# The second-layer bias of a mixture-of-experts stage: a product of TensorE per tile, or a weighted copy added by VectorE

### What does this kernel compute?

```python
N, D, E, H = 6250, 256, 8, 1024
logits = x @ Wr + br
top_p, top_idx = top_k(softmax(logits), 2)
weights = top_p / top_p.sum(-1, keepdims=True)
xe = layernorm(x) * ln_g[e] + ln_b[e]            # for each expert e
h = gelu(xe @ W1[e] + b1[e])
y[e] = h @ W2[e] + b2[e]                         # b2: (8, 256)
x = x + sum over the two chosen e of weights[e] * y[e]
```

### What does the change do?

The selector product is gone from TensorE; the second layer's first product of a tile opens the bank instead. All 8 rows of `b2` are loaded once, repeated over the 128 partitions (1 MB written, in SyncE's queue, ahead of the loads of the tiles' rows). For each tile VectorE reads the expert's number into a register, multiplies that expert's bias row by the row weights into `wb` (two operations of 128x256), and the two operations that weighted the bank become weight-and-add. The building of the selector and of the three bf16 parts is dropped.

```diff
@@ layout
-        sel = inacc(EXPERTS * P // 2).bitcast(BF16).rearrange("p (e n) -> p e n", n=P)
+        wb = inacc(2 * D).rearrange("p (j d) -> p j d", j=2)
+        b2_bc = w2s[:, 0:EXPERTS * D]
@@ SyncE, after the last group of rows, before the first load_xe
+            sp.dma_start(b2_bc, b2.rearrange("(o e) d -> o (e d)", o=1).to_broadcast([P, EXPERTS * D])).then_inc(s["b2_in"], 16)
@@ ScalarE, loads of the weights
-                                (bacc[0:EXPERTS, :], b1[:, :]),
-                                (b2s[0:EXPERTS, :], b2[:, :])):
+                                (bacc[0:EXPERTS, :], b1[:, :])):
@@ VectorE, while the rows are still being sorted
...
-            def bias_rows(k):
...
-            late = {LATE_AT: late_weights, LATE_AT + 1: out_weights, LATE_AT + 2: lambda: bias_rows(0),
-                    LATE_AT + 3: lambda: bias_rows(1), LATE_AT + 4: lambda: bias_rows(2)}
+            late = {LATE_AT: late_weights, LATE_AT + 1: out_weights}
@@ early_set
-                L.after(dve.memset(sel[:, :, :], 0.0))
-                for e in range(EXPERTS):
-                    a = dve.tensor_scalar(sel[0:96, e, :], pm[0:96].to_broadcast([96, P]), float(e), None, ALU.is_equal)
-                a.then_inc(s["sel_ready"], 1)
@@ VectorE, weigh
             def weigh(t, par):
+                e = expert_of(dve, t)
+                until(dve, s["ys_ready"], t)
+                for j in range(2):
+                    a = dve.tensor_scalar(wb[:, j, :], b2_bc[:, ds(e * D, D)], wid[par][:, j, 0:1], None, ALU.mult)
+                L.after(a)
                 dve.wait_ge(s["l2_done"], MOE_PARTS * (t + 1))
                 dve.wait_ge(s["xe_free"], t + 1)
                 until(dve, s["y_add"], 32 * (t - 1))
                 dve.tensor_copy(nid[par].rearrange("p (j o) -> p j o", o=1), wid[par][:, :, 1:2])
                 for j in range(2):
-                    a = dve.tensor_scalar(ys[par][:, j, :], bank[6 + par][:, j * D:(j + 1) * D], wid[par][:, j, 0:1], None, ALU.mult)
+                    a = dve.scalar_tensor_tensor(out=ys[par][:, j, :], in0=bank[6 + par][:, j * D:(j + 1) * D], scalar=wid[par][:, j, 0:1],
+                                                 in1=wb[:, j, :], op0=ALU.mult, op1=ALU.add)
                 a.then_inc(s["ys_ready"], 1)
@@ VectorE, before its turn for tile 1
             moe(0, 0)
+            dve.wait_ge(s["b2_in"], 16)
             moe(1, 1)
@@ TensorE, layer2
                 if q == 0:
                     until(pe, s["ys_ready"], t - 1)
-                    pe.matmul(bank[6 + par][:, :], sel[:, ds(e, 1), :].rearrange("p o n -> p (o n)"),
-                              brows[:, :].rearrange("p (o d) -> p o d", o=1).to_broadcast([P, 2, D]), start=True, stop=False,
-                              skip_group_check=True)
...
-                        pe.matmul(to[j], hi, w_hi, start=False, stop=False, skip_group_check=True)
+                        pe.matmul(to[j], hi, w_hi, start=(c == 0 and j == 0), stop=False, skip_group_check=True)
@@ TensorE, before the first tile
-            pe.wait_ge(s["sel_ready"], 1)
```

More of the change, by code:

```diff
@@ L213, in build_program @@
         rdeg = sb("rdeg", [P, NT])
-        brows = sb("brows", [P, D], BF16)
         b1T = sb("b1T", [P, EXPERTS * HC])
@@ L231, in build_program @@
         o_s, b_s, u_s = (early[:, k * D:(k + 1) * D] for k in (1, 2, 3))
-        bres = lend("b", D)
-        b2s = lend("b", D)
         w_qu = lend("b", DC * (HID + D)).rearrange("p (c n) -> p c n", c=DC)
@@ L240, in build_program @@
         sqj = lend("b", D)
-        bsplit = lend("b", D // 2).bitcast(BF16)
         bacc = lend("b", HIDDEN)
@@ L283, in build_program @@
         pcol = tiny(1)
-        pm = tiny(1)
         gpre = tiny(DC)
@@ L360, in build_program @@
             var_ready ln_sd ln_ready xn_ready xnT_mm xnT_ready z_mm z_ready z_copied
-            sd_ready rstd_ready sel_ready qu_weights
+            sd_ready rstd_ready b2_in qu_weights
             cmp_ready counts_ready srcf_ready qcol_ready cols_ready steps_in dstf_ready stepT_ready tables_ready
@@ L1060, in _ @@
             dve.memset(cnt[:, :], 0.0)
-            dve.memset(brows[:, :], 0.0)
             dve.memset(mv1[:, HID:HID + 2], 1.0)
@@ L1071, in _ @@
             dve.tensor_scalar(before[:, :], iota[:, :], pcol, None, ALU.is_gt)
-            for k in range(3):
-                a = dve.tensor_scalar(pm[32 * k:32 * k + 32], pcol[32 * k:32 * k + 32], -32.0 * k, None, ALU.add)
-            L.after(a)
             def stats(n):
@@ L1321, in out_weights @@
             def out_weights():
-                dve.tensor_scalar(go_bc[:, :], go_bc[:, :], float(D) ** 0.5, None, ALU.mult)
-                L.after(dve.tensor_copy(bres[0:EXPERTS, :], b2s[0:EXPERTS, :]))
-            def bias_rows(k):
[L1326 to L1332, removed]
+                L.after(dve.tensor_scalar(go_bc[:, :], go_bc[:, :], float(D) ** 0.5, None, ALU.mult))
             dve.wait_ge(s["acc_zeroed"], 1)
@@ L2060, in _ @@
             moe(MOE_TILES - 1, 1)
-N_WEIGHTS = 20
+N_WEIGHTS = 19
 LN_SORT = 11
```

### What does the profiler show before the change?

One profiled execution on the slowest core, in us unless ns is written; L12 is line 12 of the kernel. 1 busy time (PEld: TensorE's weight loads), 2 busy tenths in 40 slices (PEclk: granted clock), 3 DMA queues, 4 the chain that ended last, 5 costly groups with the idle time before them and its releaser, 6 DMA issues. The chain is left out here.

```text
span 2000.0 us, 33934 instructions
## 1 busy us (share of the span) xinstructions
PE 1598.8 (80%) x9446; PEld 1357.9 (68%) x9447; DVE 1102.4 (55%) x3042; ACT 900.3 (45%) x1840; POOL 1138.0 (57%) x1142
## 2 busy tenths in 40 slices
PE   6766767767777788887786555699999999999996
PEld 5644545545655555555565344599999999999995
DVE  6522222322445567675675688656666666666663
ACT  6611111111223334344543477556666666666662
POOL 3177777777777777777777347733333333333333
PEclk8988888888989899998888755699999999999998
DMA  8344444434357667676676557577777777777775
GB/s 219 114 128 123 112 119 118 118 114 120 109 152 240 198 208 218 203 224 211 203 218 205 166 168 241 176 218 215 216 223 215 211 215 222 220 213 214 222 219 127
DMA packets 188107, 368.71 MB, mean 184 GB/s; under 512 B 33340, under 2 KB 134188, under 8 KB 173640
## 3 DMA queue, kind: packets, MB, share of 16 engines
q0 software_dynamic: 77280, 252.37, 45.1%
q1 hardware_dynamic: 102992, 113.64, 17.5%
q10 hardware_dynamic: 7736, 1.52, 0.4%
HBM read 287.94 MB, written 80.26 MB: 184 GB/s over the span
## 5 line engine op out<-in xcount | busy, mean ns | idle before, releaser
L696 POOL DMA_INDIRECT w2s_lent<-z_d,edge_tabs_lent x784 | 775.8, 990 | 287.8 <-issue 238.4
L1811 PE MATMUL bank<-w2s_lent,G 128*128 x976 | 278.0, 435 | 103.9 <-POOLq L684 103.8
L1306 DVE TENSOR_TENSOR acc_lent<-acc_lent,bank 128x258 f32 x244 | 102.5, 420 | 468.8 <-PE bank L1811 464.5
L1811 PE MATMUL bank<-w2s_lent,S_lent 128*128 x976 | 271.0, 427 | 96.8 <-POOLq L684 94.7
L1811 PEld LDWEIGHTS bank<-w2s_lent,G 128*128 128x128 f32 x976 | 204.9, 216 | 168.8 <-issue 133.0
L1811 PEld LDWEIGHTS bank<-w2s_lent,S_lent 128*128 128x128 f32 x976 | 202.4, 213 | 160.9 <-issue 125.8
L738 POOL DMA_INDIRECT out_dram<-G,acc_lent x112 | 179.4, 1602 | 215.5 <-DVE G L1648 118.8
L1030 ACT ACTIVATE G<-bank,acc_lent 128x256 f32<-128x256 f32 x448 | 188.3, 472 | 198.5 <-PE bank L1999 112.1
L2019 PE MATMUL bank<-w2s 128*128 128x256 f32 x896 | 264.4, 295 | 6.5 <-DMA w2s<-w_d 6.5
L1627 DVE TENSOR_TENSOR acc<-w1s,acc 128x512 fp32r<-128x512 f32 x224 | 155.0, 693 | 203.8 <-ACT acc L999 183.8
L1997 PE MATMUL bank<-w2s,acc 128*128 128x256 f32 x896 | 258.7, 289 | 2.8 <-issue 2.8
(11 more groups left out here) (323 smaller groups left out, 2832.6 us busy)
## 6 DMA issues: line engine op xcount, KB each, us to landing
w2s<-w_d POOLq DMA_DIRECT2D x112, 1024.0 KB, 5.4
w_d<-w2s_lent SPq DMA_DIRECT2D x64, 256.0 KB, 3.8
acc_lent<-bucket_d SPq DMA_DIRECT2D x56, 266.0 KB, 3.6
w2s_lent<-z_d,edge_tabs_lent POOLq DMA_INDIRECT x784
bu_d<-w2s_lent SPq DMA_DIRECT2D x98, 128.0 KB, 2.5
w2s_lent<-bu_d SPq DMA_DIRECT2D x14, 768.0 KB, 8.4
w1s<-in_L_ffn_W_dram SPq DMA_DIRECT2D x8, 1024.0 KB, 6.1
w2s_lent<-in_L_ffn_W_dram SPq DMA_DIRECT2D x32, 256.0 KB, 5.2
```

The costliest lines, as they stand in the source:

```text
L696: pool.indirect_dma_start(out=ring_rows[:, row % (RING * QUAD), 0:D], out_offset=None, in_=z_d[:, :], in_offset=bass.IndirectOffsetOnAxis( ...
L1306: dve.tensor_tensor(to, to, bank[j % DEPTH][:, 0:ACCW], ALU.add).then_inc(s["acc_done"], 1)
L1811: m = pe.matmul(bank[j % DEPTH][:, 0:ACCW], S_of[j % DEPTH][:, k, :], rows[:, ds(bases[j], ACCW)], start=(k == 0), stop=(k == QUAD - 1))
```

### How long did it take before?

| what | value |
|---|---|
| time, median of 3 | 2000.86 us (1998.24 to 2005.89) |
| profiled execution, its own time | 2001.66 us |
| profiled execution, span | 2000.0 us |
| granted TensorE clock, mean of the span | 0.891 |
| busy TensorE / VectorE / ScalarE / GpSimd | 80% / 55% / 45% / 57% |
| first and last bias product start | 1300.8 us, 1973.8 us |

### What was expected?

The prediction took the kernel to be bound by TensorE from about 1300 us on. Its sum was 2000.9 - 12.3 = 1988.6 us, with VectorE's added work and the head at zero; it predicted 1988.5 us, range 1982 to 1998.

### What happened to the run time?

Change in run time: +0.58%.

| what | before | after |
|---|---|---|
| time, median of 13 | 2000.86 us | 2010.92 us (2005.49 to 2018.91) |
| profiled execution, its own time | 2001.66 us | 2008.41 us |
| span | 2000.0 us | 2006.6 us |
| granted TensorE clock, mean | 0.891 | 0.892 |

The ratio is 1.0058, 95% interval 1.0041 to 1.0075: slower, where 0.6% faster was forecast.

The account below looks back on a forecast made before the run.

Parts of the forecast that it names:

- the bias product costs 0.22 us a tile: TensorE, start of layer two: without the bias product 0.22 us a tile leaves the time, over 56 tiles 12.3 us.
- the new operations' size, and room on VectorE: VectorE: two new multiplications at most 0.48 us each, weight-and-add near that; it idles 3.5 us a tile before W1's low halves.
- a later VectorE is absorbed: VectorE to TensorE: results are made nearly a tile ahead, so the added work puts nothing on the path.
- strongest way to the other side: VectorE's additions delay TensorE 0.5 us a tile (28 us), 1 MB load 4.8 us: 2021 us; chance of slower 0.07.
- VectorE's delay: VectorE, each tile: two multiplications, a register read and a link add an estimated 1.0 to 1.6 us.
- nothing for the head: Before the first tile: selector construction saves a microsecond or two, 1 MB load's 4.8 us falls in waiting; both counted zero.

### Why was the prediction wrong?

The main cause of the slower time: VectorE's new work (a register read and two bias products) stands between the end of a tile's second layer and the weighted rows that the output additions wait for. The additions' transfers therefore slide into the next load of W2, which lands later than TensorE needs it: a tile lost 0.39 us by this. Moving the same work half a tile earlier turned 2010.9 us into 1990.0 us (2001.8 for the kernel before in that comparison).

**Right: the bias product costs 0.22 us a tile, and this can be gained.** With the product taken out and nothing added a tile took 11.93 instead of 12.14 us. With the whole change, but VectorE's bias work placed half a tile earlier, it took 11.93 us too, and the kernel 0.9945 of the time before, 11.8 us less: the forecast gain of 12.3 us.

**Right: the new operations' size, and room on VectorE.** The two bias products take 351 ns each where at most 480 had been allowed, weight-and-add takes 477 ns like the weighting it replaces, and VectorE keeps over 130 us of idle time in the expert part.

**Wrong: that a later VectorE is absorbed because its results are made nearly a tile ahead.** That holds for the halves of W1 and of the hidden rows, which TensorE reads. The weighted rows have another reader: GpSimd, which adds them to the output and takes its work in order, with the loads of W2 behind the additions. In the kernel before, the slack on that route was not a tile but 1.26 us: that long the first half of W2 had landed before its first use. The change delayed the weighted rows by 1.53 us a tile (4.28 us after the second layer's end, 2.75 before) and left a mean of 0.48 us; TensorE's rows show 18 waits for it in the 45 tiles or so from 1340 to 1900 us, where they showed none before. The forecast put this term at nothing, and it cost about 22 us (0.39 us a tile). The prediction had named later W2 loads as its strongest way to the other side, with 7 chances in 100.

Where the margin went is told by the traces and two runs. The load itself is issued only 0.14 us later (0.92 us after its half is free, 0.78 before) but takes 6.42 us instead of 5.45. In the kernel before, few packets of the additions start 1 to 4 us after the load's issue, when most of its own packets start: 3 on average. In the kernel after they are 65; the 31 of 44 loads that more than ten such packets cross land in 6.70 us, the other 13 in 5.75. With the additions left out and VectorE as late as ever, the loads land in 5.3 us and TensorE's waits from 1340 to 1900 us fall from 13.2 to 1.0 us. That run also took the additions' time out of GpSimd's stream, so it shows that the additions carry the delay; that it is their transfer more than their issue rests on the landing times.

With the load put ahead of the addition it is issued as early as before and still takes 6.19 us: 2005.0 us, a partial cure. There the additions' packets start no earlier after the load's issue than in the kernel before. A second late transfer takes their part: SyncE loads the next tile's rows only when VectorE has taken the last ones, behind the weighing, 4.88 us after the second layer's end instead of 3.31. In that run these rows cross 22 of 45 loads and one is crossed by an addition; the 23 land in 6.99 us and the other 22 in 5.40. So by these landings the late hand-over reaches the W2 loads in two ways, and a new order of GpSimd's work closes only one; no run changes the load of the rows alone.

On the order of GpSimd's work the Trainium skill, "TensorE: Matmul & The Clock Gate", section "Architectural detail: the array is 16× 32×32, not 1× 128×128", says that its queue is strictly first in, first out for each of its cores. The trace agrees: the W2 load, free to go by TensorE's semaphore, starts only on the heels of an addition that had waited 4.26 us for VectorE.

Another mechanism would have slowed the same loads. The Trainium skill, "SBUF — State Buffer", section "SBUF: two separate sides", says that GpSimd can't write descriptors while VectorE runs an operation in a two-port mode, which holds the ports that the two engines share, so that its DMAs seem blocked. No run here shows that as the cause: with the same SBUF-to-SBUF bias products at another place the loads landed in 5.58 us, and with the products late but the additions gone in 5.3 us.

**The sum of the tiles.** Without the product a tile should take 11.93 us and took 12.32, so the waits cost 0.39 us a tile. Over 56 tiles that is 21.8 us lost against 11.8 gained: 10.0 us slower, beside the 10.1 measured. That the two agree to a tenth is luck, as the sum takes every tile for a steady one: in the two traces the time from the second layer's first product to its last grew by 9.3 us, from 682.4 to 691.7. The rows of the waits name only 0.29 us a tile (13.2 us in 45 tiles). Every wait also swallows the 0.16 us by which a product's row overlaps the next, and in the wait looked at closely the step behind it was 0.1 us longer.

**Right in size, not in what it is made of: VectorE's delay.** Estimated were 1.0 to 1.6 us a tile, and 1.53 is inside, but its larger part was not the two products, for which up to 0.96 us had been allowed. VectorE had 56.5 us of idle time ahead of them that no engine ended, and without the register read it was 10.2 us; the hand-over then came 0.86 us earlier, a tile took 12.02 us and the kernel 1991.4 us, against 2003.4 for the kernel before in that comparison. The read itself shows 0.31 us in the trace, followed by register steps of 0.19 us, and VectorE does three a tile instead of two.

**Not contradicted: nothing for the head.** SyncE issued the 1 MB load of the repeated bias at 1255.9 us and it landed 7.7 us later; the rows of the first tile were asked for at 1258.2 us, and TensorE turned them at 1274.3 us straight behind its other work, without a wait. That shows no delay by the 1 MB load; what the dropped construction of the selector gave is not shown.

**Not settled.** The run with the product taken out and nothing added had the same tile of 11.93 us as the one with VectorE's work placed earlier, but a median 3.7 us higher; their intervals against the kernel before (0.9939 to 0.9972 and 0.9928 to 0.9962) overlap. In the traces the two are alike from the second layer's first product to its last, 671.4 and 672.4 us, and differ ahead of it: that product starts at 1306.5 and at 1295.9 us. But in the kernel before, whose head is that of the former, it starts at 1300.9 us, so one trace of each can't separate a gain at the head (the selector's construction, the splitting of the bias) from chance.

### What carries over to other kernels?

Before work is moved from a saturated engine to one with idle time, follow every result of the second engine to all its readers, and on through each in-order queue to the next thing that the saturated engine waits for; the margin that counts is the time from that thing's landing to its use, here 1.26 us, not the idle share. Put added work where its engine waits anyway and off the stretch between an input's arrival and the hand-over, as precomputing half a tile earlier did here. A later small transfer need not delay the issue of a large one to hurt: it is enough that the two now move at the same time. Nor is one queue all that hangs on a hand-over: here a load of SyncE's queue was late by it too.

### What did the runs show of the hardware?

- Transfers that move in the middle of a 1 MB load go with a later landing. Loads with more than ten packets of the additions to DRAM (128 rows of 1 KB each) started 1 to 4 us after their issue landed in 6.70 us in the kernel after; those that nothing crossed landed in 5.40 us before, and 5.3 us was the median with no additions at all. Loads crossed by the tile rows of another queue (1064-byte packets) landed in 6.99 us. Row packets that started later did not show: 229 of them a load, 5.41 us.
- A register read on VectorE's sequencer, with the address worked out from it, puts about 0.8 us ahead of the operation that uses it (56.5 against 10.2 us of idle time over 56 tiles), though the read's own row shows 0.31 us.
- In the one wait measured so, 0.30 us in TensorE's rows was a loss of 0.57 us by the starts of its products.
